# Norms with roots by token, loads and fills begun during the norm, and causal rows handed on per head

## The diff under test

The norm makes the variance by token into one column per 128 tokens, takes root and reciprocal there (128 x 4 per chunk) and spreads the result over the partitions by a product with the identity, interleaved over the chunks. The stack's and the causal phase's weights, tables and zeroed buffers get buffers that live from before the norm; their loads and fills stand in the norm's block. The rotary table is loaded in two parts, the second waited for by GpSimd alone. The causal phase stores each head's context rows directly into an on-chip tile and its denominators as two rows per quarter into a 128 x 256 tile; one reciprocal and eight products with a selecting matrix spread them. The last stack adds its result to `x` quarter by quarter, three of them earlier, and stores the quarters itself. The blocks that cleared semaphores are gone: the next phase's sync engine clears them as its first work, and the last ones are cleared by three engines.

```diff
+    def clear_earlier(self, eng):
+
+        for sm in self.stale:
+            eng.sem_clear(sm)
+
+    def phase_ends(self, but=()):
+
+        self.stale = [sm for sm in self.used if sm not in but]
+        self.used = [sm for sm in self.used if sm in but]
+
...
+        @block.sync
+        def _(sp):
+            g.sem.clear_earlier(sp)
+            if ahead:
+                ahead.load(sp)
+
+        if ahead:
+            @block.gpsimd
+            def _(pool):
+                ahead.preset(pool)
+
         @block.tensor
         def _(pe):
+
+            def variances(b):
+                pe.wait_ge(s_sq, b + 1)
+                for t in range(4):
+                    mm = nc.tensor.matmul(ps[:, 4 + b, t:t + 1], sq[:, b, t, :], g.mean_w[:, 0:1],
+                                          start=True, stop=True, skip_group_check=True)
+                mm.then_inc(s_var, 1)
+
+            def widen(b):
+                pe.wait_ge(s_rs, b + 1)
+                for t in range(4):
+                    mm = nc.tensor.matmul(ps[:, b, t * P:t * P + P], rs[:, b, t:t + 1].to_broadcast([P, P]),
+                                          g.ident[:, :], start=True, stop=True, skip_group_check=True)
+                mm.then_inc(s_wide, 1)
+
             for b in range(4):
                 nc.tensor.matmul(ps[:, b, :], g.mean_w[:, :], g.x[:, CH * b:CH * b + CH],
                                  start=True, stop=True).then_inc(s_mean, 1)
-            for b in range(4):
-                pe.wait_ge(s_sq, b + 1)
-                nc.tensor.matmul(ps[:, 4 + b, :], g.mean_w[:, :], sq[:, b, :],
-                                 start=True, stop=True).then_inc(s_var, 1)
+            variances(0)
+            for b in range(1, 4):
+                variances(b)
+                widen(b - 1)
+            widen(3)
...
         def _(act):
-            for b in range(4):
+
+            def square(b):
                 act.wait_ge(s_xc, b + 1)
-                nc.scalar.activation(sq[:, b, :], xc[:, b, :], ACT.Square).then_inc(s_sq, 1)
-            for b in range(4):
+                nc.scalar.activation(sq[:, b, :, :].rearrange("p t n -> p (t n)"), xc[:, b, :], ACT.Square
+                                     ).then_inc(s_sq, 1)
+
+            def root(b):
                 act.wait_ge(s_var, b + 1)
-                nc.scalar.activation(sd[:, b, :], ps[:, 4 + b, :], ACT.Sqrt, bias=g.eps[:, 0:1]).then_inc(s_sd, 1)
+                nc.scalar.activation(sd[:, b, :], ps[:, 4 + b, 0:4], ACT.Sqrt, bias=g.eps[:, 0:1]).then_inc(s_sd, 1)
+
+            square(0)
+            for b in range(1, 4):
+                square(b)
+                root(b - 1)
+            root(3)
...
+            def centre(b):
                 dve.wait_ge(s_mean, b + 1)
                 nc.vector.tensor_tensor(xc[:, b, :], g.x[:, CH * b:CH * b + CH], ps[:, b, :],
                                         ALU.subtract).then_inc(s_xc, 1)
-            for b in range(4):
+
+            def invert(b):
                 dve.wait_ge(s_sd, b + 1)
                 nc.vector.reciprocal(rs[:, b, :], sd[:, b, :]).then_inc(s_rs, 1)
-                dve.wait_ge(s_rs, b + 1)
+
+            def scale(b):
+                dve.wait_ge(s_wide, b + 1)
                 if split:
                     for h in range(2):
                         rows = slice(h * HALF, h * HALF + HALF)
-                        nc.vector.tensor_tensor(own(g.za, h, CH * b, CH), xc[rows, b, :], rs[rows, b, :], ALU.mult)
+                        nc.vector.tensor_tensor(own(g.za, h, CH * b, CH), xc[rows, b, :], ps[rows, b, :], ALU.mult)
                 else:
-                    nc.vector.tensor_tensor(g.za[:, CH * b:CH * b + CH], xc[:, b, :], rs[:, b, :], ALU.mult)
+                    nc.vector.tensor_tensor(g.za[:, CH * b:CH * b + CH], xc[:, b, :], ps[:, b, :], ALU.mult)
+
+            for b in range(3):
+                centre(b)
+            invert(0)
+            centre(3)
+            invert(1)
+            scale(0)
+            for b in range(2, 4):
+                invert(b)
+                scale(b - 1)
+            scale(3)
...
+class Stack:
+
+    CONSTS = 16 * 8
...
+    def load(self, sp):
+
+        d = self.g.d
+        rope = d["rope"].rearrange("p (t f d) -> p t f d", t=TILES, f=4)
+        n = 0
+        for dst, src in ((self.rope[:, 0:4, :, :], rope[:, 0:4, :, :]),
+                         (self.qks[:, :, :, :], d["qk_scale"].partition_broadcast(P)),
+                         (self.mask[:, :, :], d["mask"].rearrange("p (a b) -> p a b", a=2)),
+                         (self.carry_w[:, :], d["carry"]),
+                         (self.b2c[:, :], d["b2"]), (self.lng[:, :], d["ln_g"]), (self.lnb[:, :], d["ln_b"]),
+                         (self.b1c[:, :, :, :], d["b1"].rearrange("p (l a b) -> p l a b", l=DEPTH, a=2))):
+            sp.dma_start(dst, src).then_inc(self.consts, 16)
+            n += 16
+        assert n == self.CONSTS
+        self.load_qkv(sp, 0)
+        self.load_o(sp, 0)
+        sp.dma_start(self.rope[:, 4:TILES, :, :], rope[:, 4:TILES, :, :]).then_inc(self.rope_in, 16)
+        self.load_ff(sp, 0)
+
+    def preset(self, pool):
+
+        self.nc.gpsimd.memset(self.qT[:, :, :, :, :], 0.0)
+        self.nc.gpsimd.memset(self.aT[:, :, :, :, :, :], 0.0)
+        self.nc.gpsimd.memset(self.kT[:, 1, :, :], 0.0)
+        self.nc.gpsimd.memset(self.vA[:, 1, :], 0.0)
...
-                             (b2c[:, :], g.d["b2"]), (lng[:, :], g.d["ln_g"]), (lnb[:, :], g.d["ln_b"]),
...
-                n += 16
...
 
             def load_x(p, e):
                 sp.dma_start(xst[:, e, :], shifted(g.za, p * PAIR + e * P, P)).then_inc(x_in[e], 16)
 
-            load_qkv(sp, 0)
             load_x(0, 0)
             load_x(0, 1)
...
+            if out is not None:
+                for b in range(4):
+                    sp.wait_ge(x_sum, b + 1)
+                    sp.dma_start(out[:, b * CH:b * CH + CH], g.x[:, b * CH:b * CH + CH]).then_inc(out_stored, 16)
+                sp.wait_ge(out_stored, 64)
...
-            walk(dve, pair)
-
-            dve.wait_ge(za_done, DEPTH * PAIRS)
-            for h in range(2):
-                r = slice(h * HALF, h * HALF + HALF)
-                nc.vector.tensor_tensor(g.x[r, :], g.x[r, :], own(g.za, h, 0, SEQ), ALU.add)
+            def sums(pair, L, p, **on):
+
+                pair(L=L, p=p, **on)
+                if L == DEPTH:
+                    for b in ((0, 1, 2), (), (3,))[p]:
+                        wait(dve, za_done, (DEPTH - 1) * PAIRS + 2 * b + 2)
+                        for h in range(2):
+                            r = slice(h * HALF, h * HALF + HALF)
+                            cols = slice(b * CH, b * CH + CH)
+                            last = nc.vector.tensor_tensor(g.x[r, cols], g.x[r, cols], own(g.za, h, b * CH, CH),
+                                                           ALU.add)
+                        last.then_inc(x_sum, 1)
+
+            walk(dve, lambda **on: sums(pair, **on))
...
-            nc.gpsimd.memset(qT[:, :, :, :, :], 0.0)
-            nc.gpsimd.memset(aT[:, :, :, :, :, :], 0.0).then_inc(zeroed, 1)
-            nc.gpsimd.memset(kT[:, 1, :, :], 0.0).then_inc(zeroed, 1)
-            nc.gpsimd.memset(vA[:, 1, :], 0.0).then_inc(zeroed, 1)
-            pool.wait_ge(zeroed, 3)
...
+                    if L == 0 and isinstance(p, int) and p == 2 and e == 0:
+                        pool.wait_ge(rope_in, 16)
...
+    def preset(self, pool):
+
+        self.nc.gpsimd.memset(self.va[:, :, :, :], 1.0)
+        self.nc.gpsimd.memset(self.mpart[:, :, :, :], -3.0e38)
+        self.nc.gpsimd.memset(self.vh[:, :, :, :], 0.0)
+        self.nc.gpsimd.memset(self.nought[:, :], 0.0)
+        self.nc.gpsimd.memset(self.qs[:, :, :], 0.0)
+        self.nc.gpsimd.memset(self.ks[:, :, :], 0.0).then_inc(self.zeroed, 1)
+        pool.wait_ge(self.zeroed, 1)
+        self.nc.gpsimd.memset(self.ks[32:64, :, :], 1.0)
...
                 sp.wait_ge(o_done, head + 1)
                 for q in range(NG):
-                    sp.dma_start(ctx_d[head, :, q * CH:(q + 1) * CH], oa[32 * q:32 * q + BD + 1, head % 2, :]
+                    sp.dma_start(ctx[head * BD:(head + 1) * BD, q * CH:(q + 1) * CH],
+                                 oa[32 * q:32 * q + BD, head % 2, :]).then_inc(o_stored[head % 2], 16)
+                    at = head * BD + 2 * q
+                    sp.dma_start(den[at:at + 2, :],
+                                 oa[32 * q + BD:32 * q + BD + 1, head % 2, :].rearrange("p (a n) -> p a n", a=2)
                                  ).then_inc(o_stored[head % 2], 16)
 
             for head in range(NBUF):
@@ -1303,24 +1445,10 @@
                     load(head + NBUF)
                 store(head)
             for e in range(2):
-                sp.wait_ge(o_stored[e], 64 * (BH // 2))
-            for head in range(BH):
-                sp.dma_start(ctx[head * BD:(head + 1) * BD, :], ctx_d[head, 0:BD, :]).then_inc(ctx_in, 16)
```

(168 more changed lines are left out.)

160 lines of the change are left out of this document (48 added, 112 removed).

## What the kernel has to compute

```python
def _layernorm(x, axis=-1, eps=1e-05):
    m = jnp.mean(x, axis=axis, keepdims=True)
    v = jnp.var(x, axis=axis, keepdims=True)
    return (x - m) / jnp.sqrt(v + eps)
...
# A: a convolution of 64 taps per feature (times of a diagonal state space), plus u * D
# F: six layers of windowed attention (16 heads of 64, window 32, rotary tables)
#    and a gated feed-forward of 341 hidden features
# B: causal attention, 16 heads of 8 features, 2048 x 2048 scores a head:
    scores = jnp.einsum('bqhd,bkhd->bhqk', q, k) * d ** (-0.5)
    scores = jnp.where(_mask(s)[None, None], -jnp.inf, scores)
    attn = jax.nn.softmax(scores, axis=-1)
    ctx = jnp.einsum('bhqk,bkhd->bqhd', attn, v).reshape(b, s, e)
    return ctx @ out_proj_w.T + out_proj_b
```

## Baseline

| quantity | us |
|---|---|
| median of the timed runs | 4561.24 |
| the profiled execution: its own time | 4565.41 |
| the profiled execution: its span | 4563.6 |
| end of the first norm's last product on VectorE / first instruction of the convolution | 32.86 / 33.71 |
| convolution's last addition ends / first mean product of the next norm | 147.47 / 148.71 |
| first stack's loads issued, with the two of the activations among them | 177.65 to 193.48 |
| GpSimd's four fills for the first stack | 177.65 to 183.20 |
| first stack: last product into `za` ends / sums into `x_stream` end / next mean product | 2005.69 / 2010.32 / 2014.27 |
| third norm's last product on VectorE ends / causal fills on GpSimd | 2040.06 / 2040.89 to 2062.18 |
| causal: last copy of context rows begins / last addition ends / next mean product | 2646.00 / 2692.01 / 2694.65 |
| second stack: loads begin / first QKV product | 2723.79 / 2740.46 |
| second stack: first of its two last sums into `x_stream` begins / takes | 4549.94 / 2.28 |
| store of `out` issued | 4558.98 |

### Its profile

How to read it: one execution, slowest core, us unless ns; L and a number is a source line. 1 busy time by engine, 2 the same in 40 slices (tenths; PEclk the granted TensorE clock), 3 DMA queues, 4 the chain that set the end, 5 groups by cost and what they waited for, 6 DMA issues and landing times. The chain is left out here.

```text
span 4563.6 us, 102543 instructions
## 1 busy us (share of the span) xinstructions
PE 4008.8 (88%) x41896; PEld 2772.6 (61%) x41896; DVE 3630.2 (80%) x4393; ACT 3142.8 (69%) x4048; POOL 2116.4 (46%) x1191
## 2 busy tenths in 40 slices
PE   2599999999999999955999938999999999999996
PEld 1367777777777777732333315776777777777775
DVE  5488888888888888847767537888888888888885
ACT  1177777777777787732666616777777777778774
POOL 0265555555555555510000005555556555555552
PEclk5699999999999999977999969999999999999998
DMA  1111111111111111101000021111111111111110
GB/s 30 61 56 31 50 43 31 51 37 43 49 31 51 40 34 33 31 9 41 17 15 18 11 61 59 37 37 56 31 46 43 35 56 31 46 46 32 33 32 24
DMA packets 101754, 173.02 MB, mean 38 GB/s; under 512 B 27484, under 2 KB 69720, under 8 KB 99144
## 3 DMA queue, kind: packets, MB, share of 16 engines
q1 hardware_dynamic: 101448, 168.70, 12.6%
HBM read 49.57 MB, written 5.44 MB: 12 GB/s over the span
## 5 line engine op out<-in xcount | busy, mean ns | idle before, releaser
L945 POOL TENSOR_TENSOR f_rot<-f_rot 128x1024 f32<-128x1024 f32 x192 | 453.2, 2360 | 493.8 <-DVE f_rot L763 493.8
L958 POOL TENSOR_TENSOR f_kn<-f_rot,f_ny 128x1024 f32<-128x1024 f32 x192 | 367.5, 1914 | 644.2 <-DVE f_ny L838 644.2
L758 DVE TENSOR_TENSOR f_rot<-f_ps,f_tab 128x1024 f32<-128x1024 f32 x384 | 464.4, 1209 | 220.4 <-PE f_ps L403 188.7
L1340 ACT ACTIVATE ca_pt<-ca_ps 128x256 f32<-128x256 f32 (+3 forms) x928 | 337.1, 423 | 266.3 <-PE ca_ps L1414 151.2
L953 POOL TENSOR_TENSOR f_rot<-f_rot 128x1024 f32<-128x1024 f32 x192 | 454.8, 2369 | 134.4 <-DVE f_rot L763 134.3
L763 DVE TENSOR_TENSOR f_rot<-f_ps,f_tab 128x1024 f32<-128x1024 f32 x384 | 466.1, 1214 | 0.0
L949 POOL TENSOR_TENSOR f_prob<-f_prob,f_sinv 128x1024 f32<-128x1024 f32 x192 | 365.9, 1906 | 216.1 <-DVE f_sinv L801 216.1
L1498 DVE TENSOR_REDUCE ca_mpart<-ca_ps 128x1 f32<-128x1024 f32 (+7 forms) x384 | 338.0, 909 | 159.0 <-PE ca_ps L1374 79.2
L667 ACT ACTIVATE f_aT<-f_ps 64x1024 f32<-64x1024 f32 x384 | 391.3, 1019 | 101.3 <-PE f_ps L488 93.7
L474 PEld LDWEIGHTS f_ps<-f_kT,f_qT 128*64 128x64 f32 x12288 | 389.3, 138 | 104.9 <-issue 104.9
L403 PE MATMUL f_ps<-f_w_qkv,f_xst 128*128 128x512 f32 x768 | 370.3, 605 | 91.7 <-DMA f_xst<-za 75.0
(11 more groups left out here) (158 smaller groups left out, 8498.7 us busy)
## 6 DMA issues: line engine op xcount, KB each, us to landing
f_vB<-f_vA SPq DMA_DIRECT2D x192, 384.0 KB, 3.6
f_vB<-f_vA SPq DMA_DIRECT2D x192, 128.0 KB, 3.4
f_w_qkv<-in_Wqkv SPq DMA_DIRECT2D x12, 1536.0 KB, 8.4
f_xst<-za SPq DMA_DIRECT2D x192, 64.0 KB, 1.9
f_w_o<-in_Wo SPq DMA_DIRECT2D x12, 512.0 KB, 5.5
f_rope<-in_rope SPq DMA_DIRECT2D x2, 2048.0 KB, 7.5
f_w<-in_W SPq DMA_DIRECT2D x12, 341.0 KB
parts_scratch<-ca_part SPq DMA_DIRECT2D x6, 512.0 KB, 2.6
```

Of the source, the lines that this page charges most:

```text
L758: nc.vector.tensor_tensor(rot1[:, x, :].rearrange("p (h d) -> p h d", d=DH), src, cos.to_broadcast([P, HEADS, DH]), ALU.mult)
L945: nc.gpsimd.tensor_tensor(rot1[:, 0, :], rot1[:, 0, :], rot2[:, 0, :], ALU.add).then_inc(q_add, 1)
L958: nc.gpsimd.tensor_tensor(heads(kn[:, e, :]), heads(rot1[:, 1, :]), each_head(ny[:, HEADS:2 * HEADS]), ALU.mult).then_inc(k_n, 1)
```

## Timing with the edit

Run time went down by 2.3%.

The changed kernel takes 4456.09 us (median of 4 runs, 4452.14 to 4456.85), the kernel before 4561.51 us in the same comparison (4557.44 to 4566.04). The ratio is 0.9769, with a 95% interval of 0.9757 to 0.9781: 105 us less. The profiled executions differ by 108.7 us of span (4563.6 and 4454.9), and that is the difference that the two traces account for.

The account below looks back on a forecast made before the run. No engine's steady work bounds what the change touches; hand-overs between phases, each priced by its own chain, do. Savings of 13 + 24 + 26 + 15 + 26 + 7 = 111 us from 4561 give 4450 us, range 4428 to 4476.

Parts of the forecast that it names:

- First norm: First norm: four VectorE reciprocals of 3.35 us shrink to 128x4 by token, which alone counts there; 13 us less.
- First stack: First mean product to first QKV product, 47.3 us before: loads begun with the norm, transfers end last at about 24; saves 24.
- Second stack: Hand-over into the second stack: as at the first, and the preceding clearing (2.6 us) also goes; saves 26 us.
- Causal start: Start of causal phase: GpSimd fills (21.3 us) outlast the norm (about 14), so first product comes about 15 us earlier, not 23.
- Causal end: Last copy to last addition, 46 us before: direct rows, one reciprocal, twelve products at low clock take about 20; saves 26.
- End of the kernel: Kernel's end: residual sum shrinks to its last quarter, clearing before the store goes, less the final clearing; saves 7 us.
- The possible slowdown that the prediction named: Eight instead of four stores per head and shifted buffers disturb causal or stack loops by over 3%: 4580 us; slower 0.02.

## Looking back

### Why the prediction was right, and where its steps were off

The prediction said 4450 us, range 4428 to 4476, and 4456.09 us was measured. Its picture held: the steady work of the engines doesn't change, and the time is won where one phase hands over to the next. The main cause of the measured outcome is the shortening of these six hand-overs, by 122.1 us together in the profiled executions (13.1 at the start, 29.3 ahead of the first stack, 17.4 ahead of the causal phase, 27.2 at its end, 27.3 ahead of the second stack, 7.9 at the end of the kernel). The forecast for the same six was 111. The total came out close because the two stacks, which the forecast left as they were, became 17.2 us longer.

- First norm, forecast 13, measured 13.1. The four reciprocals of 3.35 us became four of 0.18, and the norm itself 12.1 us shorter (25.9 to 13.8); the other 1.0 us lies ahead of its first product and behind its last. With the old norm put back in the changed kernel the time rose by 36.7 us to 4492.79: 11.6 + 12.4 + 5.1 + 8.0 at the four norms in the traces. Each norm is 12 to 15.6 us shorter, but behind a norm that isn't the last to end, the gain counts only in part.
- First stack, forecast 24, measured 29.3. The step that failed: "they still take about 16 us to issue, ... so the transfers, not the shorter norm, now end last". The loads were issued in 8.7 us, the rest of the rotary table landed 1.5 us after the norm's end, and the activations took 2.2 us from issue to landing. What ended last was the norm: with the old one put back, this way became 12.4 us longer, nearly the 13.0 us by which that norm is longer here. The 16 us of issuing held waits of the issuing queue (4.11 us for one load). The order of the loads made part of them: with loads after the norm it took 13.1 us with the rotary table whole and 10.1 with the table in two pieces.
- Second stack, forecast 26, measured 27.3. Here the transfers did end last, as forecast: the activations took 7.1 us from issue to landing, behind the rest of the table. With loads and fills after the norm the kernel took 4471.8 us, and with the rotary table in one piece as well 4480.4. So over the whole kernel, both stacks and the causal phase, beginning loads and fills early is worth 24.3 us over beginning them after the norm with the table whole, of which a table in two pieces alone would have brought 8.6; with an early start that order brings nothing (4453.6 us with the table whole).
- Causal start, forecast 15, measured 17.4. The reason held: GpSimd's fills, ending at 1993.0, set the start and not the norm, ending at 1986.5. With the three large fills moved behind the norm the first product came 6.35 us earlier. But beginning the fills early was no gain for this first product: with loads and fills both after the norm it came just as soon (22.29 us after the stack, against 22.37). The traces of the two kernels split the 17.4 us into 12.0 for the norm, 3.7 for the clearing block and 3.2 for the moved sum, less 1.5 of longer waiting behind the norm. Unforeseen were 3.5 us on the way to the first score: in the kernel before, a cast that began during a fill took 3.88 us in place of 1.23, and the early fills ended that.
- Causal end, forecast 26, measured 27.2. The way through DRAM (25.1 us from the last copy to the first reciprocal) became 7.1, and reciprocal, products and additions 11.7 in place of 20.9. The forecast had TensorE start there at its low clock; it was granted 0.80 of full clock, against 0.50 before. No run put one part of this way back alone; the split is read from the two traces.
- End of the kernel, forecast 7, measured 7.9. But the forecast counted the moved sum as free, and that is the term that was missing. Three quarters of the residual sum (six additions, 4.22 us) now stand in VectorE's order between two steps of the last feed-forward chain. The next step of that chain starts 4.3 us later, TensorE stands still for 4.21 us and its granted clock falls (0.67 instead of 0.90 over the second stack's tail); six products take 2.90 us in place of 1.53. The tails of the two stacks, from the last but two update of `za` to the last, grew from 24.5 and 22.5 us to 31.6 and 31.7, which is 16.3 of the 17.2 us. With the whole sum behind the last step the kernel took 4445.46 us, 10.6 us less, although 4.25 us more of sums then stand at the end of each stack; 7.5 of the 10.6 are the tails less these sums, and most of the rest is a granted clock that came out higher in the second stack, as it did in a run that left the sums in place.

The clearing blocks were not tried alone either. By the traces, from a phase's last work to the next norm's first product pass 0.3 us at each place instead of 1.2, 4.0 and 2.6, so that 6.9 us of the 122.1 lie there.

The forecast had the gain of the hand-overs 11 us too small and left out 17 us of longer stacks, and the two misses cancelled for the most part; that is luck. The possible slowdown that the prediction named, a disturbance of the loops by more stores per head and shifted buffers, did not come: the causal loop took 558.6 us against 559.1, and up to the last but two update of `za` in each stack the two kernels differ by at most 0.6 us.

### What to carry to other kernels

Work moved forward off the end is free only if the engine's order has a hole there: an in-order engine that sits in a chain with others passes each microsecond on, and the idle time that it makes can lower TensorE's clock as well. Shortening one of several things that a block's end waits for is worth only the distance to the next; list what ends when (ahead of the causal phase: norm 1986.5, fills 1993.0) before adding up gains. A difference of 2 or 3 us between two traces can be the granted clock alone; look whether a kernel with another edit shows it at the same place before giving it to yours. And when bytes must land before work begins, put what the first step needs at the front of the queue, or start early enough that the order doesn't matter.

### What the runs showed of the hardware that was not expected

- A VectorE cast and a GpSimd fill did not run side by side here; the one that began later stood still until the other was done. Alone, a cast of 128x2048 from f32 to bf16 took 1.22 to 1.23 us. With the large fills moved behind the norm, one cast began at 1992.88 during a fill that ended at 1995.40, and ended 1.08 us after it; the next began at 1998.84 during a fill that ended at 2001.63, and ended 1.08 us after that. With all fills after the norm the same held for casts of 4.86 and 4.56 us, which each ended 1.09 us after the fill. The other way round, a fill of 32x6144 that began while a cast ran took 6.17 us, against 5.21 alone. The subtraction of 128x2048 f32 took 2.29 us beside a fill and without one. The Trainium skill ("GPSIMD Engine Reference", section "8. Key points") tells of contention with VectorE's instructions in a two-port mode or with two on-chip inputs. The cast agrees, if it is of the first kind, which no run here shows; the subtraction has two such inputs and was not held up by a fill, and the measurement decides.
- Issuing one load took up to 4.11 us at the first stack of the kernel before and 5.90 at its second, with the whole 2048 KB table at the head of the queue. With loads after the norm and the table whole the longest took 3.44 and 4.58 us, with loads after the norm and the table in two pieces 1.23 and 2.11, in the changed kernel 1.78 and 2.27. But with the old norm, early loads and the table in two pieces one took 3.65 us. So an issue time read from one kernel is partly waiting and does not carry over to another; the order of the loads is part of the reason and not all of it.
